# A slot with both evacuations first, one ScalarE chain per pair, and copies placed in GpSimd's time

### What is the reference?

```python
def _top_p_attention(X, W1, W2, W3):
    q = X @ W1.T @ W2.T
    k = X @ W3.T
    probs = softmax(q @ k.T, axis=-1)
    # keep, in each row, the largest probabilities until their sum reaches 0.9
    idx = jnp.argsort(-probs, axis=-1)
    sp = jnp.take_along_axis(probs, idx, axis=-1)
    cs = jnp.cumsum(sp, axis=-1)
    mask = zeros.at[rows, idx].set(cs - sp < 0.9)
    A = probs * mask
    return A / jnp.maximum(A.sum(-1, keepdims=True), 1e-12)

R = S + eye(N); R = R / R.sum(-1, keepdims=True)
for n in range(2):
    A = _top_p_attention(Xa, W1, W2, W3)
    Xf = R @ Xf
    Xa = A @ Xa
    Z = Z + Xf @ U1[n].T + Xa @ U2[n].T
# then x + layernorm(h + Z) * gain + shift
```

### What was edited?

ScalarE's slot p now treats only pair p+1: both exponentials, then the sign sums at the first threshold, the relu sums, and the other two counts, with the 16 copies of pair p-1 placed between, three, five and two of them where ScalarE waits for GpSimd. VectorE's slot evacuates both tiles of pair p+1 first, then opens the window of pair p, searches and masks it. TensorE issues all eight logit chunks of pair p+1 with a propagation unit after each from the second on, and then the transposes and products of pair p-1. GpSimd follows with its formulas of one pair at a time, and the second threshold's formula takes `g0` ahead of `f`. Slots run from -1 to 16, where VectorE's ran from 0 to 16 and the others' to 17 with the first pair treated ahead of them. Formulas and the number of counts are the same.

```diff
-        RX_UNITS = [[2 * p, 2 * p + 1] if p < FILL else [p + FILL] if p + FILL < PAIRS else []
-                    for p in range(PAIRS + 2)]
+        def rx_units(p):
+
+            p += 1
+            return [2 * p, 2 * p + 1] if p < FILL else [p + FILL] if p + FILL < PAIRS else []
...
-                pool.wait_ge(f_ready, s * PAIRS + pr + 1)
-                op(tt(a, a, m["f"], ALU.subtract))
                 pool.wait_ge(g0_ready, s * PAIRS + pr + 1)
                 op(tt(b, m["g0"], th, ALU.mult))
-                op(tt(m["l0"], a, b, ALU.add))
+                op(tt(a, a, b, ALU.add))
+                pool.wait_ge(f_ready, s * PAIRS + pr + 1)
+                op(tt(m["l0"], a, m["f"], ALU.subtract))
                 op(tt(b, c, m["l0"], ALU.mult))
                 op(ts(b, b, 1e-6, None, ALU.max))
                 op(tt(c, b, m["npw"], ALU.pow))
...
-                first_threshold(s, 0)
                 for p in range(PAIRS):
+                    first_threshold(s, p)
                     second_threshold(s, p)
                     third_threshold(s, p)
-                    if p + 1 < PAIRS:
-                        first_threshold(s, p + 1)
                     window_top(s, p)
...
             def slot(s, p):
-                gp = s * PAIRS + p
+                gp = s * PAIRS + p + 1
                 done = 0
...
-                    if p < 2:
+                    if p < 1:
...
-                        idx = units_before(s, p - 2) + i
+                        idx = units_before(s, p - 1) + i
...
-                if p < PAIRS:
+                if p + 1 < PAIRS:
+                    exp(s, p + 1, 0)
+                    exp(s, p + 1, 1)
+                    transposed(3)
                     act.wait_ge(t0_ready, gp + 1)
-                    shortfall(s, p, 0)
+                    below(s, p + 1, 0, 0)
+                    transposed(1)
+                    act.drain()
+                    below(s, p + 1, 1, 0).then_inc(g0_ready, 1)
                     transposed(2)
                     act.drain()
-                    shortfall(s, p, 1).then_inc(f_ready, 1)
+                    shortfall(s, p + 1, 0)
                     transposed(1)
                     act.drain()
-                    below(s, p, 0, 0)
-                    transposed(2)
+                    shortfall(s, p + 1, 1).then_inc(f_ready, 1)
+                    transposed(5)
                     act.drain()
-                    below(s, p, 1, 0).then_inc(g0_ready, 1)
+                    act.wait_ge(t1_ready, gp + 1)
+                    below(s, p + 1, 0, 1)
                     transposed(1)
                     act.drain()
-                    if p + 1 < PAIRS:
-                        exp(s, p + 1, 0)
+                    below(s, p + 1, 1, 1).then_inc(g1_ready, 1)
+                    act.drain()
                     transposed(2)
-                    act.wait_ge(t1_ready, gp + 1)
-                    below(s, p, 0, 1)
-                    transposed(2)
-                    act.drain()
-                    below(s, p, 1, 1).then_inc(g1_ready, 1)
+                    act.wait_ge(t2_ready, gp + 1)
+                    below(s, p + 1, 0, 2)
                     transposed(1)
                     act.drain()
-                    if p + 1 < PAIRS:
-                        exp(s, p + 1, 1)
-                    transposed(2)
-                    act.wait_ge(t2_ready, gp + 1)
-                    below(s, p, 0, 2)
-                    transposed(1)
-                    act.drain()
-                    below(s, p, 1, 2).then_inc(g2_ready, 1)
+                    below(s, p + 1, 1, 2).then_inc(g2_ready, 1)
                     act.drain()
                 transposed(16 - done)
...
-                exp(s, 0, 0)
-                exp(s, 0, 1)
-                for p in range(PAIRS + 2):
+                for p in range(-1, PAIRS + 1):
                     slot(s, p)
...
-            def settled(s, pr, reg):
+            def settled(s, pr, reg, between):
                 window_search(pr % 3)
+                between()
...
             def slot(s, p):
-                ahead, behind = p + 1 < PAIRS, 1 <= p <= PAIRS
-                if ahead:
-                    evacuate(s, p + 1, 0, (0, 1))
-                if p >= 1 and RX_UNITS[p - 1]:
-                    scaled(s, RX_UNITS[p - 1][-1])
-                if p >= 3:
-                    attended(s, p - 3)
-                if ahead:
-                    evacuate(s, p + 1, 0, (2, 3))
-                if behind:
-                    window_open(s, p - 1)
-                    window(s, p - 1, 0)
-                    window(s, p - 1, 1)
-                if ahead:
+                units = rx_units(p)
+                if p + 1 < PAIRS:
+                    evacuate(s, p + 1, 0)
                     evacuate(s, p + 1, 1)
-                if len(RX_UNITS[p]) == 2:
-                    scaled(s, RX_UNITS[p][0])
-                if behind:
-                    settled(s, p - 1, reg)
-                    mask(s, p - 1)
+                if p >= 2:
+                    attended(s, p - 2)
+                if len(units) == 2:
+                    scaled(s, units[0])
+
+                def between():
+
+                    if units:
+                        scaled(s, units[-1])
+
+                if 0 <= p < PAIRS:
+                    window_open(s, p)
+                    window(s, p, 0)
+                    window(s, p, 1)
+                    settled(s, p, reg, between)
+                    mask(s, p)
+                else:
+                    between()
...
-                evacuate(s, 0, 0)
-                evacuate(s, 0, 1)
-                for p in range(PAIRS + 1):
+                for p in range(-1, PAIRS + 1):
                     slot(s, p)
-                attended(s, PAIRS - 2)
...
             def slot(s, p):
-                rx = [(r, c) for r in RX_UNITS[p] for c in range(ACH)]
-                ahead, behind = p + 1 < PAIRS, 2 <= p
-                after = AFTER_UNIT if behind else AFTER_FILL
-                if ahead:
-                    logits(s, p + 1, 0)
-                    logits(s, p + 1, 1)
-                for n in range(16):
-                    if behind:
-                        transposes(s, p - 2, n)
-                    for r, c in rx[len(rx) // 16 * n:len(rx) // 16 * (n + 1)]:
+                rx = [(r, c) for r in rx_units(p) for c in range(ACH)]
+                behind = p >= 1
+
+                def propagated(n):
+
+                    for r, c in rx[:n]:
                         propagate(s, r, c)
-                    if behind and n > 0:
-                        attend(s, p - 2, n - 1)
-                    if ahead and n in after:
-                        logits(s, p + 1, after[n])
+                    del rx[:n]
+
+                if p + 1 < PAIRS:
+                    for i in range(2 * NCH):
+                        logits(s, p + 1, i)
+                        if i > 0:
+                            propagated(1)
+                for n in range(16 if behind else 0):
+                    transposes(s, p - 1, n)
+                    propagated(2)
+                    if n > 0:
+                        attend(s, p - 1, n - 1)
                 if behind:
-                    attend(s, p - 2, 15)
+                    attend(s, p - 1, 15)
+                propagated(len(rx))
...
-                for i in range(2 * NCH):
-                    logits(s, 0, i)
-                for p in range(PAIRS + 2):
+                for p in range(-1, PAIRS + 1):
                     slot(s, p)
...
```

More of the change, by code:

```diff
@@ L904, in attend @@
                 last.then_inc(tiles_used, 1)
-            AFTER_FILL = {1: 2, 2: 3, 3: 4, 4: 5, 5: 6, 6: 7}
-            AFTER_UNIT = {1: 2, 2: 3, 3: 4, 4: 5, 10: 6, 11: 7}
             def slot(s, p):
-                rx = [(r, c) for r in RX_UNITS[p] for c in range(ACH)]
-                ahead, behind = p + 1 < PAIRS, 2 <= p
-                after = AFTER_UNIT if behind else AFTER_FILL
-                if ahead:
-                    logits(s, p + 1, 0)
-                    logits(s, p + 1, 1)
-                for n in range(16):
-                    if behind:
-                        transposes(s, p - 2, n)
-                    for r, c in rx[len(rx) // 16 * n:len(rx) // 16 * (n + 1)]:
-                        propagate(s, r, c)
-                    if behind and n > 0:
-                        attend(s, p - 2, n - 1)
-                    if ahead and n in after:
-                        logits(s, p + 1, after[n])
+                rx = [(r, c) for r in rx_units(p) for c in range(ACH)]
+                behind = p >= 1
+                def propagated(n):
+                    for r, c in rx[:n]:
+                        propagate(s, r, c)
+                    del rx[:n]
[9 more added lines that the diff above has]
+                        attend(s, p - 1, n - 1)
                 if behind:
-                    attend(s, p - 2, 15)
+                    attend(s, p - 1, 15)
```

(5 more changed lines are left out.)

### What did one profiled run look like?

One profiled execution on the slowest core, in us unless ns is written; L12 is line 12 of the kernel. 1 busy time (PEld: TensorE's weight loads), 2 busy tenths in 40 slices (PEclk: granted clock), 3 DMA queues, 4 the chain that ended last, 5 costly groups with the idle time before them and its releaser, 6 DMA issues.

```text
span 2651.2 us, 39835 instructions
## 1 busy us (share of the span) xinstructions
PE 1766.4 (67%) x11872; PEld 1531.0 (58%) x11872; DVE 1895.9 (72%) x4732; ACT 1524.6 (58%) x1218; POOL 1273.5 (48%) x3103
## 2 busy tenths in 40 slices
PE   4757777766677777556875647745677767775747
PEld 1546666656666666446464546634666666664646
DVE  5457777777777777776627877787777777777877
ACT  2566666666666666662284536644666666667512
POOL 0255555555665555660055515542555555656402
PEclk9979888888888888777997868877888888887778
DMA  1333222111122221000053112211221222210111
GB/s 45 105 92 111 60 61 65 57 57 56 57 61 60 61 65 55 1 1 13 16 164 96 52 42 59 62 37 50 62 65 56 60 59 61 63 49 1 39 32 33
DMA packets 160138, 148.43 MB, mean 56 GB/s; under 512 B 17281, under 2 KB 157825, under 8 KB 159873
## 3 DMA queue, kind: packets, MB, share of 16 engines
q1 hardware_dynamic: 159872, 145.49, 19.0%
HBM read 141.23 MB, written 4.19 MB: 55 GB/s over the span
## 4 chain that ended last, share of the span: by engine, by line
issue 45%; POOLq 45%; POOL 6%; DVE 3%; PE 1%; DVEq 1%; ACT 0%
POOLq L207 42%; POOLq L242 2%; POOL stats L238 2%; POOL stats L232 2%; POOL stats L231 1%; PE pv L902 1%; POOLq L350 0%; DVE win L559 0%; PE lg L955 0%; POOL stats L348 0%; DVE cand L562 0%; POOL stats L346 0%; PE aux L891 0%; DVEq L488 0%; DVE e L797 0%
## 5 line engine op out<-in xcount | busy, mean ns | idle before, releaser
L406 ACT ACTIVATE junk<-e,stats 128x4096 uint8<-128x4096 f32 x192 | 712.2, 3710 | 27.5 <-POOL stats L238 16.6
L540 DVE TENSOR_SCALAR_CACHE_REDUCE e<-lg 128x1024 f32<-128x1024 f32 x256 | 308.5, 1224 | 407.3 <-PE lg L861 397.0
L430 ACT ACTIVATE pt<-aux 128x512 f32<-128x512 f32 x512 | 291.1, 592 | 533.1 <-PE aux L891 521.1
L397 ACT ACTIVATE e<-e,stats 128x4096 f32<-128x4096 f32 x64 | 237.4, 3710 | 399.8 <-DVE stats L547 397.1
L891 PE MATMUL aux<-ident,e 128*128 128x128 f32 x2048 | 355.4, 304 | 147.8 <-DVE e L714 147.8
L902 PE MATMUL pv<-xaE,pt 128*128 128x129 f32 x2048 | 314.6, 304 | 127.3 <-ACT pt L430 109.7
L891 PEld LDWEIGHTS aux<-ident,e 128*128 128x128 f32 x2048 | 285.1, 159 | 196.9 <-DVE e L714 157.1
L562 DVE MAX8 cand<-win 128x8 f32<-128x256 f32 x1088 | 382.6, 414 | 21.2 <-issue 1.3
L902 PE MATMUL pv<-hE,pt 128*128 128x129 f32 x2048 | 311.9, 302 | 127.9 <-ACT pt L430 108.2
L874 PE MATMUL sacc<-hE,s_ring 128*128 128x129 f32 x2048 | 312.6, 304 | 99.3 <-DVE xf L688 89.8
L874 PE MATMUL sacc<-xf,s_ring 128*128 128x128 f32 x2048 | 313.2, 305 | 94.0 <-DVE rx_pair L688 85.3
(11 more groups left out here) (202 smaller groups left out, 2266.8 us busy)
## 6 DMA issues: line engine op xcount, KB each, us to landing
s_ring<-in_adj_t SPq DMA_DIRECT2D x1024, 128.0 KB, 2.1
xf_rows<-rx_pair SPq DMA_DIRECT2D x16, 128.0 KB, 2.1
e<-xf_rows SPq DMA_DIRECT2D x1, 2048.0 KB, 8.2
out<-e SPq DMA_DIRECT2D x8, 256.0 KB, 2.3
k_hi<-in_u_t SPq DMA_DIRECT2D x4, 64.0 KB, 3.8
win<-in_w_tt SPq DMA_DIRECT2D x2, 64.0 KB, 2.9
ident<-in_ident SPq DMA_DIRECT2D x1, 64.0 KB, 9.4
win<-in_w_t SPq DMA_DIRECT2D x2, 32.0 KB, 2.7
```

Of the source, the lines that this page charges most:

```text
L397: last = a_(buf[:], buf[:], ACT.Exp, bias=m["negm"][:, v:v + 1], scale=LS, accum_out=m["z"][:, v:v + 1])
L406: return a_(junk[:], ring(s, 2 * pr + v)[:], ACT.Sign, bias=m[f"t{n}"][:, v:v + 1], scale=-1.0, accum_out=m[f"g{n}"][:, v:v + 1])
L430: a_(pt[i % 2][:], aux[i % 2][:], ACT.Copy).then_inc(tiles_copied, 1)
L540: v_.tensor_scalar(buf[:, CH * c:CH * (c + 1)], lg[i % 2][:], 1.0, None, ALU.mult, ALU.max, accum_out=mx[:, c:c + 1]).then_inc(logits_read, 1)
```

### How long did it take before?

| | before |
|---|---|
| time, median of 3 (lowest to highest) | 2647.02 us (2643.77 to 2652.75) |
| profiled execution: time / span | 2652.95 us / 2651.2 us |
| PE, DVE, ACT, POOL busy | 67%, 72%, 58%, 48% |
| granted TensorE clock, mean | 0.832 |
| DVE idle before L540 (evacuation), x256 | 407.3 us, of it 397.1 for PE lg L861 |
| ACT idle before L397 (exponential), x64 | 399.8 us, of it 397.1 for DVE stats L547 |
| ACT idle before L430 (copy), x512 | 533.1 us, of it 521.1 for PE aux L891 |
| PE idle before L902 (attend) | 127.3 and 127.9 us, most for ACT pt L430 |

### Faster or slower?

Slower: a run takes 9.7% more time than it did.

| | before | after |
|---|---|---|
| time, median (lowest to highest) | 2647.45 us (2643.77 to 2652.75) | 2906.45 us (2904.31 to 2907.27) |
| ratio, 95% interval | | 1.0975 (1.0955 to 1.0995) |
| span of the profiled execution | 2651.2 us | 2902.5 us |
| DVE idle before the evacuation, for PE lg | 397.0 us | 330.1 us |
| ACT idle before the sign counts, for POOL stats | 16.6 us | 541.9 us |

A forecast was written before the change was run, and what follows sets the result against it. The prediction took each slot, one pair of row tiles, to be bound by one serial loop through ScalarE's chain and TensorE's late logits; its terms summed to 70 to 71 us, no gain in steady pitch, giving 2660 us, range 2575 to 2745.

The forecast's parts named there:

- One serial loop, with the logits behind the copied groups: In TensorE's order the next pair's logits stand behind all 16 transposed groups, making each slot one serial loop of 70 to 71 us.
- the two formula terms: In the slot's sum, GpSimd's first threshold was put at 7.5 us and the next threshold at 5.5 us.
- No gain in the steady pitch at 70 to 71 us: Per slot, VectorE's waits vanish into a longer ScalarE loop, so the 70 to 71 us slot brings no steady gain.
- Five copies longer than the formula that they cover: ScalarE's five copies take about 7 us against about 3.3 for the formula, as TensorE makes one group in 2.2 us.
- Filling gains 20 us a step, the last pair gives as much back: At step ends, filling one stage shorter saves perhaps 20 us; the last pair's selection, awaiting its own chain, returns about that.
- Leaning slower, for half a microsecond per slot of unmodelled waits: Unmodelled waits and TensorE slow after idling at the slot's end add about half a microsecond per slot; slower had chance 0.50.
- The strongest other side: Five copies hide fully, evacuation runs at VectorE's pace: pitch near 67 us, 2,550 us in all; faster by over 0.3% had 0.40.

### Why was the prediction wrong?

The forecast was 2660 us (2575 to 2745) and a chance of one half for slower; the kernel took 2906.45.

**The main cause.** In the new order GpSimd's small formulas lie on one serial loop with ScalarE's counts, and VectorE's instructions with two SBUF inputs, the mask and the window, hold GpSimd's operations until they end (4.35 us for a subtraction that takes 0.20). The mask (two of 4.44 us) fell on the third threshold's formula, which took 13.2 us instead of the 5.5 of the forecast; with the mask made to wait for that formula it took 5.0 and the kernel 2750.91 us, 155.5 less. The window (pieces of 1.3 us) fell on the first threshold, 10.4 us instead of 7.3; with the window made to wait as well it took 7.3 again and the kernel 2679.01, another 71.9 less. That is 227 of the 261 us between the kernel after and the kernel before (2645.85 beside these runs). With the mask left in its place but cut into quarters, so that the formula took 11.6 us, the kernel took 2855.82: the length of the instruction in progress counts, and not only where the mask stands.

**One serial loop, with the logits behind the copied groups: right.** The forecast summed the slot as one such loop. The slot after is such a loop, and VectorE idles in it for logits (12.4 us a slot). Summed term by term from one slot of the trace, with the predicted size in brackets: second exponential 3.9 (4), first threshold 10.4 (7.5), four counts 17.3 (17.5), five copies 9.0 (7), two counts 8.3 (8.3), third threshold 13.2 (5.5), last count and copy 4.3 (4.5), last product and first logits 3.9 (3), evacuation 11.4 (13): 81.7 us, where 70 to 71 were forecast. That the copies were 2.0 us too short in the forecast and the evacuation 1.6 too long, which nearly cancels, is luck.

**The step that failed: the two formula terms.** The sum had 7.5 us for GpSimd's first threshold and 5.5 for its third. They were taken as such operations ran in the old order, about half a microsecond each, and the forecast never asked what VectorE would be executing at their new time. They measured 10.4 and 13.2 us and are 10.6 of the 11.4 us that the sum lacked. The trace of before had the evidence: under its mask two operations of 0.2 us took 4.30 and 4.24 us. Little hung on them there, since ScalarE waited only 41.5 us for GpSimd in all; after, it waited 541.9 us.

**No gain in the steady pitch at 70 to 71 us: right once the holds are gone.** With mask and window both kept off these two formulas the mean pitch was 70.6 us, in the kernel before 70.9. The 72.4 us from which the forecast started was one interval, a little above that mean.

**Five copies longer than the formula that they cover: right, a little small.** They took 9.0 us; the formula's last operation ended at 655.3 us and ScalarE went on at 661.13.

**Filling gains 20 us a step, the last pair gives as much back: the gain was half of that.** With the holds gone, the first mask of the first step came 9.1 us earlier and the way to the second step's first mask was 11.3 us shorter, but the last two intervals cost 24.7 us more in the first step and 23.0 in the second. That leaves a loss of some 27 us which the forecast had at nothing, about as much as the whole distance of 24.6 us between the two traced spans; what each wait at the ends adds was not taken apart by a run.

**Leaning slower, for half a microsecond per slot of unmodelled waits: right in sign, wrong in kind.** The forecast expected TensorE to come back slow from idling, and it did. After it had stood still for 12.77 us its granted clock was 0.50 of full speed from 680 to 688 us, the lower of its two levels (1.2 of 2.4 GHz), and 0.53 from 683 to 691; the last products of the pair took 2.09 us where such products took 1.06:

```profile
662.93 1.06 PE L897 MATMUL pv<-hE,pt 128*128 128x129 f32 x8
...
686.96 2.09 PE L897 MATMUL pv<-hE,pt 128*128 128x129 f32 x8 [12.77 <-ACT pt L430]
```

This is part of the 3.9 us above where 3 were forecast; the holds cost more than ten times that difference.

**The strongest other side, copies that hide fully and a pitch of 67 us:** it did not happen; the copies outlasted the formula that they cover by 5.8 us.

### What carries over to other kernels?

When a reorder puts small GpSimd operations on the critical path, lay them against VectorE's timeline first: in these runs each one that started under a mask or window instruction, with two SBUF inputs, lasted until that instruction ended. A wait that makes the big instruction start behind the awaited formula can pay where VectorE has slack: here 8.36 us of waiting for the threshold took the place of 12.4 us of waiting for logits. Where it cannot be moved, cutting it into pieces lets one operation through at each seam (50.6 us gained here, of 155.5 by the wait). Durations read from the old order hold only as long as the neighbours on the other engine stay the same.

### What did the runs show of the hardware?

A held GpSimd operation is recorded as busy, not as idle: 4.35 us for a subtraction of 128x2 numbers that takes 0.20 us, with no wait named before it. It is not only the record's end that is late: the next operations start 4.50 and 4.39 us behind the held ones, where 0.34 is usual. The hold therefore does not appear among GpSimd's waits, only in the mean of its group (1147 and 1657 ns against 194 and 196 with the mask moved) and as another engine's wait for GpSimd.

Between two mask instructions laid back to back one held operation got through, in whole and in quarter pieces alike, and VectorE paid little for being cut: eight quarter instructions took 9.66 us, two whole ones 8.88.
